# Norm, projections and attention in one block, q and k from SBUF to SBUF, inverse roots of the layer norms as a power on GpSimd

### What does this kernel compute?

```python
# x: (32, 500, 64); h: (32, 496, 128)
def tok(x, W, b, gamma, beta):                 # a convolution over 5 taps, ReLU, batch norm
    win = concatenate([x[:, i:i + 496, :] for i in range(5)], -1)
    y = relu(einsum('btk,ok->bto', win, W) + b)
    mean, var = y.mean((0, 1)), square(y - mean).mean((0, 1))
    return (y - mean) * rsqrt(var + 1e-5) * gamma + beta

def attn(x, Wq, bq, Wk, bk, Wv, bv, Wo, bo):   # 8 heads of 16; exact gelu
    q, k, v = (gelu(x @ W.T + b) in heads for W, b in ((Wq, bq), (Wk, bk), (Wv, bv)))
    o = softmax(q @ k.T / 4) @ v
    return gelu(o @ Wo.T + bo)

def ffn(x, ...):                               # an LSTM over 496 steps that picks one of 4 modules at each
    logits = [h, c, x_t] @ W_sel.T + b_sel
    g = (x_t @ W_ih.T + h @ W_hh.T + b)[argmax(logits)]
    c = sigmoid(f) * c + sigmoid(i) * tanh(g_); h = sigmoid(o) * tanh(c)

def layernorm(x): return (x - x.mean(-1)) / sqrt(x.var(-1) + 1e-5)

h = tok(x, ...)
h = h + attn(layernorm(h), ...)
h = h + ffn(layernorm(h), ...)
```

### What was edited?

Layer norm 1, projections and attention are one block with all eight PSUM banks shared. q and k stacks of all four sequences are filled by 12 transfers each straight from the parts in SBUF; the weights are reordered so that a part's rows come dims first. v is projected with time on the partitions, its bias by a matmul of ones, and its gelu is written directly to where attention reads it. The memsets and the constants go to the convolution's block, as does the preparation of the recurrence's weights (28 steps on DVE). The halves of attention are now 2 heads x 256 queries: the turned scores are 8 matmuls of 256 columns where there were 16 of 128. The inverse roots are a power on GpSimd. Matmuls of zeros (keep_clock) stand between the matmuls of both norms.

```diff
@@ convolution block @@
+                nc.gpsimd.memset(power[:, :], -0.5).then_inc(s_pw, 1)
...
+                for i in range(B):
+                    nc.gpsimd.memset(vt[i][:, :, :, HD:2 * HD], 1.0).then_inc(s_c, 1)
+                for i in range(B):
+                    pool.wait_ge(s_c, 2 + B + i)
+                    nc.gpsimd.memset(kk[i][KROWS:ROWS, :, :], 1.0).then_inc(s_c, 1)
...
                 for n in range(B_ALL):
                     seq(n, n % 2)
+                    if n >= SET_UP_FROM:
+                        for i in range(2 * (n - SET_UP_FROM), 2 * (n - SET_UP_FROM) + 2):
+                            set_up_lstm(dve, i // 8, i % 8)
@@ layer norm 1, projections, attention @@
-            sp.wait_ge(s_store[n], 48)
-            for a, (qp, kp) in enumerate(PAIRS):
-                at = slice(a * HD, (a + 1) * HD)
-                sp.dma_start(qk[par][at, :, :], q_d[n, :, qp, :].rearrange("(h d) t -> d h t", d=HD)).then_inc(s_ld[par], 16)
-                sp.dma_start(kk[par][at, :, :], k_d[n, :, kp, :].rearrange("(h d) t -> d h t", d=HD)).then_inc(s_ld[par], 16)
-            sp.dma_start(vx[par][:, :, :, :], v_d[n]).then_inc(s_ld[par], 16)
...
-                    sp.dma_start(q_d[n], parts[0][n][:, :, :]).then_inc(s_store[n], 16)
-                    sp.dma_start(k_d[n], parts[1][n][:, :, :]).then_inc(s_store[n], 16)
-                    sp.dma_start(v_d[n], vt[n][:, :, :, :]).then_inc(s_store[n], 16)
+                def stack_q(n, part):
+                    for a, (qp, kp) in enumerate(PAIRS):
+                        if qp == part:
+                            sp.dma_start(qk[n][a * HD:(a + 1) * HD, :, :], parts[0][n][:, part, :]).then_inc(s_ld[n], 16)
+                def stack_k(n, part):
+                    for a, (qp, kp) in enumerate(PAIRS):
+                        if kp == part:
+                            sp.dma_start(kk[n][a * HD:(a + 1) * HD, :, :], parts[1][n][:, part, :]).then_inc(s_ld[n], 16)
                 for n in range(B):
+                    sp.wait_ge(s_split, 4 * n + 1)
+                    stack_q(n, 0)
+                    sp.wait_ge(s_kc, 2 * n + 1)
+                    stack_k(n, 0)
+                    sp.wait_ge(s_split, 4 * n + 4)
+                    stack_q(n, 1)
+                    stack_q(n, 2)
+                    sp.wait_ge(s_kc, 2 * n + 2)
+                    stack_k(n, 1)
+                    sp.wait_ge(s_kr, 2 * n + 2)
+                    stack_k(n, 2)
...
-                            nc.scalar.activation(sd[:, n - 1, 0, :], var[(n - 1) % 2][0:CH, 0:NCH], ACT.Sqrt, bias=eps[0:CH, 0:1]).then_inc(s_sd, 1)
-                            nc.vector.reciprocal(sd[:, n, 1, :], sd[:, n, 0, :]).then_inc(s_rs, 1)
+                    nc.vector.tensor_scalar(sd[:, n, 0, :], wide[n % 2][0:CH, T:T + NCH], EPS, None, ALU.add).then_inc(s_sd, 1)
+                    nc.gpsimd.tensor_tensor(sd[:, n, 1, :], sd[:, n, 0, :], power[:, :], ALU.pow).then_inc(s_rs, 1)
...
+                for _ in range(6):
+                    keep_clock(pr[0], 512)
+                centred(0)
+                keep_clock(pr[0], 512)
+                centred(1)
...
+                for k in range(2, 3 * B):
+                    project(k // 3, k % 3)
...
+                            nc.tensor.matmul(to[0:m, c * C:(c + 1) * C], ones[:, 0:m], bp[:, BV], start=True, stop=False)
+                            last = nc.tensor.matmul(to[0:m, c * C:(c + 1) * C], XH[:, n, c * Q:c * Q + m], aw[:, 2, :], start=False, stop=True)
...
-                    for q in range(HALF):
+                    for hl in range(2):
                         for at in range(0, PART[k], 32):
                             m = min(32, PART[k] - at)
-                            last = nc.tensor.matmul(t_bank[k % 2][at:at + m, q * Q:q * Q + PART[c]],
-                                                    kk[par][:, HALF * j + q, k * Q + at:k * Q + at + m],
-                                                    qk[par][:, HALF * j + q, c * Q:c * Q + PART[c]], start=True, stop=True)
+                            last = nc.tensor.matmul(t_bank[k % 2][at:at + m, 2 * Q * hl:2 * Q * hl + w],
+                                                    kk[n][:, 2 * hp + hl, k * Q + at:k * Q + at + m],
+                                                    qk[n][:, 2 * hp + hl, 2 * Q * cp:2 * Q * cp + w], start=True, stop=True)
...
-                        set_up_lstm(dve, n, h)
-                    nc.scalar.activation(XH[:, n, c * Q:c * Q + PART[c]], f_bank[:, 2 * C:2 * C + PART[c]], ACT.Copy).then_inc(s_fc, 1)
+                    nc.vector.tensor_copy(XH[:, n, 2 * Q * cp:2 * Q * cp + width(cp)], f_bank[:, 2 * C:2 * C + width(cp)]).then_inc(s_fc, 1)
@@ layer norm 2 @@
-                    nc.scalar.preload_act_table(ACT.Sqrt)
+                for n in range(B):
+                    nc.tensor.matmul(cen[n][:, 0:T], aw[:, 3, :], XH[:, n, :], start=True, stop=True).then_inc(s_wo, 1)
+                centred(0)
+                centred(1)
+                keep_clock(512)
+                variance(0)
...
+                spread(3)
+                for _ in range(8):
+                    keep_clock(512)
```

More of the change, by code:

```diff
@@ L43 @@
 BGATES = GATES + HF
+BV = slice(BGATES, BGATES + C)
+BCOLS = BGATES + C
 LEAD = 2.0 ** 64
+SET_UP_FROM = B_ALL - 14
 GROUP = 4
@@ L278, in _ @@
                 nc.vector.tensor_tensor(bn[:, 3:4], tokv[:, 2:3], bn[:, 3:4], ALU.subtract).then_inc(s_bn, 1)
[L283 to L352, removed]
-                    nc.scalar.preload_act_table(ACT.Sqrt)
[L354 to L363, removed]
-                            nc.scalar.activation(sd[:, n - 1, 0, :], var[(n - 1) % 2][0:CH, 0:NCH], ACT.Sqrt, bias=eps[0:CH, 0:1]).then_inc(s_sd, 1)
[L365 to L398, removed]
-                            nc.vector.reciprocal(sd[:, n, 1, :], sd[:, n, 0, :]).then_inc(s_rs, 1)
-                        if n >= 1:
-                            dve.wait_ge(s_rb, n)
-                            dve.wait_ge(s_cen, n)
-                            nc.vector.tensor_tensor(normed(n - 1), cen[n - 1][:, 0:T], rb[(n - 1) % 2][:, :], ALU.mult).then_inc(s_xh, 1)
@@ L547, in audio_tower @@
[L547 to L559 removed]
+            pt = [[sb(f"pt{i}{k}", [Q, 2, 2 * Q], on=p) for k in range(NCH)] for i in range(2)]
@@ new lines, in audio_tower @@
+            nm = [sb(f"nm{i}", [Q, 4], on=p) for i in range(2)]
+            nr = sb("nr", [Q, 4], on=p)
+            mp = [sb(f"mp{i}", [Q, PARTS, 4], bf16, on=p) for i in range(2)]
+            os = sb("os", [C, 2, Q], on=p)
+            ri = sb("ri", [Q, HEADS], on=p)
+            of = sb("of", [Q, 2, C], on=p)
+            bank = [ps(f"bank{i}", on=p) for i in range(8)]
+            cen, wide, pr = bank[0:4], bank[4:6], bank[6:8]
+            s_bank, t_bank, o_bank, m_bank, f_bank = bank[0:2], bank[2:4], bank[4:6], bank[6], bank[7]
@@ L563, in audio_tower, with of_half, width @@
             block = p.enter_context(nc.Block())
+            HALVES = 8
+            ROUNDS = B * HALVES
             LAG = 2
-            def before(n, back):
-                return n == 0 and back
-            def final(n):
-                return n == B - 1
+            def of_half(g):
+                n, h = divmod(g, HALVES)
+                return n, h // 4, h % 4
+            def width(cp):
+                return PART[2 * cp] + PART[2 * cp + 1]
             @block.sync
             def _(sp):
-                for n in range(1, B):
-                    if n >= 2:
-                        sp.wait_ge(s_av, (n - 1) * HALVES * NCH)
-                    load_qkv(sp, n, n % 2)
@@ L606, in _, with keep_clock, centred @@
             @block.tensor
             def _(pe):
-                def scores(n, h, k, par):
-                    c, j = h // 2, h % 2
-                    if h == 0 and k == 0:
-                        pe.wait_ge(s_ld[par], LOADED * (n // 2 + 1))
-                    at_least(pe, s_max, 4 * (n * HALVES + h) + k - 1)
+                def keep_clock(to, n):
+                    nc.tensor.matmul(to[:, 0:n], busy[:, 0:C], busy[:, 0:n], start=True, stop=True)
+                def centred(n):
+                    pe.wait_ge(s_aff, n + 1)
+                    nc.tensor.matmul(cen[n][:, 0:T], centre, Y[:, n, :], start=True, stop=True).then_inc(s_cen, 1)
@@ new lines, in variance, with spread @@
+                def variance(n):
+                    pe.wait_ge(s_sq, n + 1)
+                    if n >= 2:
+                        pe.wait_ge(s_rb, n - 1)
+                    for c in range(NCH):
+                        last = nc.tensor.matmul(wide[n % 2][0:CH, T + c:T + c + 1], sq[n % 2][:, c * CH:(c + 1) * CH], mean_m[:, 0:1],
+                                                start=True, stop=True)
+                    last.then_inc(s_var, 1)
+                def spread(n):
+                    pe.wait_ge(s_rs, n + 1)
+                    for c in range(NCH):
+                        last = nc.tensor.transpose(wide[n % 2][:, c * CH:(c + 1) * CH],
```

(152 more changed lines are left out.)

499 lines of the change are left out of this document (243 added, 256 removed).

### What does the profiler show before the change?

The page is one execution under the profiler, slowest core; times in us unless marked ns, Lnnn a source line. Parts: engine busy times, 40 slices in busy tenths (PEclk is TensorE's granted clock), DMA queues, the critical chain, the costliest instruction groups (busy, mean ns, idle before and its releaser), DMA issues.

```text
span 1473.9 us, 102181 instructions; the slowest of 8 cores (1464.6 to 1473.9 us)
## 1 busy us (share of the span) xinstructions
PE 1396.6 (95%) x46626; PEld 1138.9 (77%) x46626; DVE 632.2 (43%) x2788; ACT 706.7 (48%) x3750; POOL 118.5 (8%) x467
## 2 busy tenths in 40 slices
PE   7974777989999999999999999999999999999999
PEld 3341666747888888888888888888888888888888
DVE  1244566723444444444444444444444444444443
ACT  2234556844444444444444444444444444444444
POOL 1032111200000000000000000000000000000000
PEclk9976799979999999999999999999999999999999
DMA  9207544000000000000000000000000000000000
GB/s 218 89 1 169 86 60 59 5 2 4 1 2 0 2 0 2 0 2 0 2 0 2 0 2 0 2 0 2 0 2 0 2 0 2 0 2 0 2 2 1
DMA packets 15593, 26.90 MB, mean 18 GB/s; under 512 B 2540, under 2 KB 10876, under 8 KB 15228
## 3 DMA queue, kind: packets, MB, share of 16 engines
q1 hardware_dynamic: 15484, 25.63, 8.6%
HBM read 19.46 MB, written 6.16 MB: 17 GB/s over the span
## 4 chain that ended last, share of the span: by engine, by line
PE 77%; issue 1%; DVE 0%; ACT 0%; POOL 0%; POOLq 0%; DVEq 0%
PE g_ig L965 15%; PE g_lf L965 12%; PE cr L998 8%; PE g_lf L988 8%; PE g_o L972 7%; PE g_o L993 7%; PE g_lf L983 6%; PE g_lf L978 5%; PE g_ig L930 4%; PE g_lf L930 2%; PE g_o L937 2%; PE g_o L923 0%; PE g_ig L923 0%; PE fill L918 0%; PE g_lf L923 0%
## 5 line engine op out<-in xcount | busy, mean ns | idle before, releaser
L965 PE MATMUL g_ig<-wh,hs 128*16 128x128 f32 (+3 forms) x7920 | 309.7, 273 | 1.1 <-issue 1.0
L1118 DVE TENSOR_SCALAR sel<-kc,behind 128x8 f32<-128x8 f32 x495 | 114.3, 231 | 424.4 <-ACT over L1090 424.4
L1090 ACT ACTIVATE over<-g_lf 128x4 f32<-128x4 f32 x495 | 86.2, 174 | 349.7 <-PE g_lf L965 349.7
L965 PE MATMUL g_lf<-wh,hs 128*16 128x68 f32 (+3 forms) x7920 | 215.4, 226 | 0.3 <-DVE hs L1137 0.3
L972 PE MATMUL g_o<-wh,hs 128*16 128x128 f32 (+3 forms) x3960 | 199.9, 273 | 0.0
L965 PEld LDWEIGHTS g_ig<-wh,hs 128*16 128x16 f32 (+3 forms) x7920 | 197.9, 100 | 2.2 <-issue 2.1
L1101 ACT ACTIVATE tc<-g_lf 128x4 f32<-128x4 f32 x496 | 86.0, 173 | 205.3 <-PE g_lf L983 205.3
L988 PEld LDWEIGHTS g_lf<-sel,vv 128*64 128x64 f32 x1980 | 105.2, 134 | 79.2 <-DVE sel L1118 28.2
L1094 ACT ACTIVATE tig<-g_ig 128x128 f32<-128x128 f32 x496 | 137.8, 278 | 38.3 <-PE fill L1019 6.6
L998 PE MATMUL cr<-c,sel 128*24 128x64 f32 (+3 forms) x3960 | 153.5, 226 | 1.3 <-issue 1.3
L1137 DVE SCALAR_TENSOR_TENSOR hs<-g_o,tc 128x4 f32<-128x4 f32 x496 | 80.6, 163 | 169.4 <-ACT tc L1101 168.4
(11 more groups left out here) (140 smaller groups left out, 2090.5 us busy)
## 6 DMA issues: line engine op xcount, KB each, us to landing
X<-x_dram SPq DMA_DIRECT2D x31, 250.0 KB, 11.5
q_stack<-q_scratch SPq DMA_DIRECT2D x24, 124.0 KB, 7.5
k_stack<-k_scratch SPq DMA_DIRECT2D x24, 124.0 KB, 8.1
v_scratch<-vt SPq DMA_DIRECT2D x4, 512.0 KB, 9.2
vx<-v_scratch SPq DMA_DIRECT2D x4, 512.0 KB, 10.5
q_scratch<-parts SPq DMA_DIRECT2D x4, 372.0 KB, 7.3
k_scratch<-parts SPq DMA_DIRECT2D x4, 372.0 KB, 7.4
wx<-w_ih_dram SPq DMA_DIRECT2D x1, 1040.0 KB
```

Source lines behind the costliest of these rows:

```text
L965: made.append(nc.tensor.matmul(bank[32 * s:32 * s + m, 0:n], hs[:, at:at + m], wh[:, s, half, cols], start=False, stop=True, skip_group_ch ...
L1118: nc.vector.tensor_scalar(sel[tt][:, ROW * nxt:ROW * (nxt + 1)], const(K_PICK)[:, ROW * tt:ROW * (tt + 1)], behind[:, 0:1], 0.5, ALU.is_gt ...
```

### How fast was the old version?

| what | value |
|---|---|
| median of 3 runs | 1475.5 us (1473.91 to 1499.06) |
| the profiled execution | 1475.68 us, its span 1473.9 us (slowest core, 2) |
| PE, DVE, ACT, POOL busy | 95%, 43%, 48%, 8% |
| last batch statistics (DVE) start | 85.86 us |
| layer norm 1 begins; its last output begins | 88.3 us; 111.39 us |
| projections: first activation; last cast of the block | 114.42 us; 130.34 us |
| first exponential of attention | 150.62 us |
| last output of attention; of layer norm 2 | 299.42 us; within 320.13 to 322.08 us |
| recurrence, from its first fill matmul | 322.92 us to the end |
| mean granted clock of TensorE in 98 to 112, 143.5 to 153, 312 to 319 us | 0.50, 0.50, 0.50 |
| mean granted clock in 325 to 330, 340 to 400 us | 0.73, 1.00 |

### Faster or slower?

Run time went down by 2.5%.

The kernel after takes 1437.3 us, the kernel before 1475: the ratio is 0.9745, with a 95% interval of 0.9717 to 0.9774. (The plain median of the four runs, 1450.93 us, holds two in which one die ran at a lower clock, and is not used.) That is faster by 2.5%, or 38 us; forecast were 63 us, and the time lies 2 us above the range.

What follows compares the result with a forecast made beforehand. The recurrence, 1151 of 1474 us, was taken as unchanged; only 235 us ahead of it could move. Savings of 29 + 16 + 9 + 10 - 1 = 63 us gave 1412 us, between 1392 and 1435.

Steps and rivals of the forecast that it cites:

- A chain of blocks in which every microsecond counts at the end: The 235 us between 88 and 323 us, ahead of the recurrence: a microsecond saved there is saved at the end.
- The affines fall from 9.7 to 2 us once the memsets are elsewhere: Norm 1: four affines, 9.72 us beside GpSimd's memsets, estimated at 2 us with the memsets in the convolution's block.
- The first gelu at 100 us, the first scores at 113 to 115: Up to first scores: first gelu about 100 instead of 114.4 us, first scores 113 to 115 instead of 143.5; saved 29.
- The direct route brings the first scores forward: Before attention: stacks filled straight from SBUF while later sequences are projected let first scores begin at 113 to 115 us.
- TensorE's waits for nothing that the profile shows fall to a quarter: Attention: of 21.8 us of such waits a quarter stays, as transfers lie mostly ahead of attention; saved 16 us.
- A half gets 0.3 us shorter with half the turned-score matmuls, with ScalarE as the limit: Undisturbed attention: ScalarE becomes the limit, some 0.3 us less for each of 32 halves; saved 9 us.
- Norm 2 8 us shorter: First matmul to recurrence's fill, 22.9 to about 15 us: no Sqrt table, four independent projections, a held clock.
- The strongest way to no gain, a lower clock in the recurrence: Recurrence, 1151 us: TensorE's mean clock about 5% lower gives back 58 us, ending near 1470 us; within 2% 0.05.

### Why was the prediction wrong in size and right in direction?

The kernel takes 1437.3 us instead of 1475. Of the 38 us, 19.7 were gained before the first scores, 13.6 in attention and 5.2 behind it. Two causes stand out where a single edit was taken back: the wider matmuls of the turned scores in attention, and the memsets that no longer run beside the affines. With 16 turned-score matmuls of 128 columns in place of 8 of 256 (and the output tile in two buffers) the kernel took 1448.5 us instead of 1424.9; with two memsets put back at the start of norm 1 it took 1445.5 instead of 1437.3. Against them stands a wait that the change brought with it: with the scaled output of attention in two buffers the kernel took 1424.9 us, 12.4 less; by the profiled spans 10.2 us of it lie in attention and 3.2 in norm 2, at a higher granted clock. The single prices overlap and do not add up to 38, and the 23.6 us are the price inside the new halves: with narrow matmuls these take 3.72 us, the old halves took 3.53. No run undoes the joining of the three blocks or the new shape of the halves by itself, so their share is not shown.

- *A chain of blocks in which every microsecond counts at the end.* Right as far as tested: with norm 1 8.3 us longer from the affines to the first gelu, the kernel took 8.3 us more, and the recurrence with its fill took 1147.0 to 1148.8 us in the kernel after and all kernels made from it. But what stands behind is not rigid: norm 2 took 18.3 to 21.5 us with the same code, as the granted clock over its first eight matmuls was between 1.00 and 0.53.
- *The affines fall from 9.7 to 2 us once the memsets are elsewhere.* Right: 1.88 us, and with two memsets back 8.14 us and 8.3 us on the kernel. The Trainium skill, "SBUF — State Buffer", section "Who interferes with whom", says that VectorE's tensor_scalar can enter a mode in which it takes the ports that it shares with GpSimd, and that whoever issues first blocks the other for its whole instruction. The trace agrees that an affine stands until a memset is through (3.6 to 3.8 us instead of 0.5). It does not agree on who is blocked: in the kernel before the first affine began 0.11 us ahead of the first memset (88.32 and 88.43 us), and yet VectorE was held up and GpSimd was not; the long memsets took 3.4 to 3.6 us each beside the affines, 3.4 in the convolution's block.
- *The first gelu at 100 us, the first scores at 113 to 115.* Mis-sized by 9 us: 104.8 and 123.8. The convolution ended 1.3 us later (1 was forecast). From the affines' start to the first gelu it took 15.2 us instead of 26.1 before, and 12 forecast. Norm 1 goes at one sequence in 2.74 us (powers start at 97.09, 99.84, 102.59 us), and a power is 1.01 us of it, to which the forecast gave no time of its own; but with the roots on ScalarE again the first gelu came no sooner (15.6 us), so what made it late is open. The projections and transfers took 19.0 us from the first gelu to the first scores, where the forecast had 14. The 12 transfers of the first stacks then take 7.7 us to issue (108.7 to 116.4 us) and another 7.4 until TensorE starts, 5.3 of which it waits. With all other sequences' transfers left out it still waited 5.0 us, so this is the time of the first stack's own 12 transfers, not competition with those of others.
- *The direct route brings the first scores forward.* True by 7 us, and worth nothing at the end: with q and k through HBM the first scores came at 130.9 us and the kernel took 1439.1 us, within the noise of 1437.3. Attention after them was 5.8 us shorter, and norm 2, which the route does not touch, was 2.8 us shorter at a higher granted clock (0.68 instead of 0.53 over its first eight matmuls); so that the two kernels come out level is in part luck. That the transfers lie ahead of attention because they are issued while later sequences are projected, and because there are stacks for four sequences, by whichever route, is my reading of the two kernels' order, and no run separates it.
- *TensorE's waits for nothing that the profile shows fall to a quarter.* Only to a half: 24.5 to 12.1 us. That they need traffic was right for the kernel after: with 36 of 48 transfers left out they are all gone and the kernel takes 1418.5 us. But the transfers still ran until about 158 us, across the first five halves, and the stop that ended at 160 us was followed by 5 us at a clock of 0.66. And the place of the transfers did not halve the waits by itself: with the transfers where they are now and the narrow matmuls back (and two output buffers), they were 23.4 us again, 15.2 while transfers ran and 8.1 behind them, in short pieces. The forecast left the matmuls' number out of this term.
- *A half gets 0.3 us shorter with half the turned-score matmuls, with ScalarE as the limit.* This is the step that failed. It was to save 9 us; a half became 0.2 us longer instead, some 6 us over 32 halves by the undisturbed stretches. That the wider matmuls make room was right, 3.53 to 3.30 us with two output buffers; but as changed every fourth half took 5.2 or 5.3 us, and the mean was 3.72. The reason was in the diff: the scaling of one output unit waits for the turning-back of the unit before it, which stands one half later in TensorE's order, and VectorE's maxima stand behind the scaling. I looked at how long engines are busy and not at which wait is placed ahead of what.
- *Norm 2 8 us shorter.* It was 1.4. The held clock is what failed: its first eight matmuls took 6.6 us at a granted clock of 0.53, behind the thin end of attention (TensorE's matmul part busy for 2.0 of the last 4.7 us). With two output buffers and an end as thin (2.6 of 4.8 us) they took 3.6 us at 1.00 and norm 2 18.3; what decides between the two is open, and even that is 3 us over the forecast's 15. The zeros put between the other matmuls did not lift the mean clock of norm 2 (0.78 with, 0.77 without them). Doing without the Sqrt table was a gain: with the root on ScalarE again norm 2 took 25.2 us and the kernel 1441.2. The Trainium skill, "ScalarE: Activation LUTs", section "What ACT_TABLE_LOAD costs", states about 1283 ns for the load itself; the trace agrees with 1.28 us.
- *The strongest way to no gain, a lower clock in the recurrence.* It did not come: the mean granted clock in the recurrence was 1.00 before and after, and fill and recurrence took 3.8 us less. The fill gives 2.3 of them (3.61 us instead of 5.95); the rest is not explained.

Without the new wait the kernel took 1424.9 us, 13 us off the forecast instead of 25 and inside its range, 3 of them by norm 2's clock; the late first scores would have been missed all the same.

### What carries over to other kernels?

When a change moves a step of an engine to another place in its order, follow each semaphore that the step waits for to the place where the other engine gives it: a wait that reaches into the next round stops everything behind it, however idle both engines look in the busy shares. Column counts do not price small matmuls: the same columns in half as many instructions made attention 17.6 us shorter, and TensorE's waits for nothing shown 11.3 us fewer. And price a route by what it does to the work that runs beside it: stacks that were there 7 us earlier bought nothing here, because attention behind them became 5.8 us longer and norm 2 happened to run at a lower clock. Before a difference of 2 or 3 us is put down to an edit, look how much the same stretch varies between kernels in which nobody touched it; norm 2 varied by 3.2 us.

### What did the runs show of the hardware that was not expected?

- A power of 124x4 float32 values on GpSimd takes 1.01 us, against 0.26 us for the root on ScalarE and 0.18 us for the reciprocal on VectorE.
- Two memsets of three partitions by 3968 bfloat16 on GpSimd (7.02 us) make four affines of 128x496 on VectorE take 8.14 us instead of 1.88; in the kernel before, with more memsets behind these two, 9.72.
- TensorE stops for up to 8 us at a time while transfers run, waiting for nothing that the profile shows: 24.5 us before, 12.1 after, none with 36 transfers left out, 23.4 with more and smaller matmuls, of which some 8 us in pieces under 1 us while hardly any transfer ran. The queue that carries instructions moved 0.75 MB where the matmuls were small and 0.62 MB where they were wide. That TensorE waits there for its own code behind the data fits all of this, but no run shows it by itself.
- A transfer from SBUF to SBUF of 124 KB landed 12.9 to 14.1 us after its issue (medians), the same piece from HBM 7.5 to 8.1 us in the kernel before and 9.5 to 10.0 us in the kernel with q and k through HBM. With the DMA engines equally busy (share 1.14) the windows view shows 119 GB/s moved from SBUF to SBUF (112 to 118 us) and 177 GB/s with q and k through HBM (130 to 140 us of that kernel).
- The same norm 2 took 18.3 to 21.5 us in six kernels: its first eight matmuls took 3.56 us at a granted clock of 1.00, 5.26 at 0.68 and 6.63 at 0.53.
